# One program for all stages of a four-layer network, with a reordered handover to its last attention block

**Trace summary.** The page is one execution under the profiler, slowest core; times in us unless marked ns, Lnnn a source line. Parts: engine busy times, 40 slices in busy tenths (PEclk is TensorE's granted clock), DMA queues, the critical chain, the costliest instruction groups (busy, mean ns, idle before and its releaser), DMA issues. The chain is left out here.

```text
span 512.6 us, 15860 instructions; the slowest of 8 cores (507.3 to 512.6 us)
## 1 busy us (share of the span) xinstructions
PE 463.9 (91%) x6463; PEld 325.3 (63%) x6463; DVE 376.4 (73%) x1391; ACT 311.7 (61%) x534; POOL 294.2 (57%) x429
## 2 busy tenths in 40 slices
PE   6789999999979998879886479899999999999995
PEld 4456776777746775352441247688778778777783
DVE  7897888888768874234326749688888888898762
ACT  1557887777757774452521036577777777778871
POOL 5677688666636431170810368677777777776331
PEclk9998999999989999999979579799999999999998
DMA  6418300000000000060520000000000000000000
GB/s 132 124 14 194 56 3 1 3 1 3 3 2 2 3 2 1 19 173 9 133 65 1 0 2 2 3 13 16 13 14 14 14 14 23 17 15 14 14 13 24
DMA packets 15323, 14.94 MB, mean 29 GB/s; under 512 B 10160, under 2 KB 14036, under 8 KB 14932
## 3 DMA queue, kind: packets, MB, share of 16 engines
q1 hardware_dynamic: 11884, 11.08, 8.8%
q0 software_dynamic: 1536, 2.50, 2.0%
q10 hardware_dynamic: 1832, 0.37, 0.4%
HBM read 6.38 MB, written 2.41 MB: 17 GB/s over the span
## 5 line engine op out<-in xcount | busy, mean ns | idle before, releaser
L692 POOL TENSOR_TENSOR first_prob<-first_prob,first_row_max 128x512 f32<-128x512 f32 (+1 forms) x39 | 38.5, 994 | 36.0 <-DVE first_row_max L821 35.7
L685 POOL TENSOR_TENSOR last_rstd<-last_moments,minus_half 98x4 f32<-98x4 f32 x32 | 32.7, 1021 | 46.0 <-DVE last_moments L776 46.0
L692 POOL TENSOR_TENSOR last_prob<-last_prob,last_row_max 128x392 f32<-128x392 f32 x48 | 40.8, 851 | 20.4 <-DVE last_row_max L821 20.4
L714 POOL TENSOR_SCALAR last_xn<-last_x_all,last_moments,last_rstd 98x96 f32<-98x96 f32 x64 | 44.5, 706 | 1.7
L685 POOL TENSOR_TENSOR first_rstd<-first_moments,minus_half 128x4 f32<-128x4 f32 (+1 forms) x26 | 25.7, 988 | 34.6 <-DVE first_moments L776 34.6
L512 PE MATMUL last_bank<-last_xn_t,last_w 128*128 128x392 f32 x96 | 44.0, 549 | 1.2 <-ACT last_xn_t L596 1.2
L1425 POOL DMA_DIRECT2D conv_down<-conv_front x48 | 23.8, 504 | 31.6 <-ACT conv_front L1377 31.6
L596 ACT ACTIVATE last_xn_t<-last_bank 96x392 f32<-96x392 f32 x32 | 15.8, 494 | 42.4 <-PE last_bank L374 42.4
L512 PE MATMUL first_bank<-first_xn_t,first_w 128*128 128x512 f32 (+1 forms) x78 | 39.8, 603 | 1.3 <-ACT first_xn_t L596 1.3
L522 PE MATMUL last_bank<-last_w,last_hid_t 128*98 128x96 f32 x384 | 36.9, 253 | 0.0
L596 ACT ACTIVATE last_prob_t<-last_bank 128x392 f32<-128x392 f32 x48 | 23.1, 505 | 21.1 <-PE last_bank L459 21.1
(11 more groups left out here) (222 smaller groups left out, 1223.2 us busy)
## 6 DMA issues: line engine op xcount, KB each, us to landing
conv_down<-conv_front SPq DMA_DIRECT2D x48, 50.8 KB, 2.5
conv_down<-conv_front POOLq DMA_DIRECT2D x48, 50.8 KB, 2.3
conv_w_hyper<-L_Wh SPq DMA_DIRECT2D x2, 1188.0 KB, 10.5
y<-last_y SPq DMA_DIRECT2D x16, 147.0 KB
first_x_all<-x SPq DMA_DIRECT2D x1, 1392.0 KB, 6.6
first_x_all<-x SPq DMA_DIRECT2D x1, 768.0 KB, 6.4
first_w<-L_w ACTq DMA_DIRECT2D x2, 144.0 KB
last_w<-L_w SPq DMA_DIRECT2D x2, 144.0 KB
```

The source lines that it names most:

```text
L685: pool.tensor_tensor(rstd[:, 0:n], moments[:, 5, 0:n], minus_half[0:TOKENS, 0:n], ALU.pow).then_inc(rstd_done, 1)
L692: pool.tensor_tensor(logits, logits, row_max[:, s, 0:2 * n].unsqueeze(2).to_broadcast([P, 2 * n, N]), ALU.subtract).then_inc(sub_done, 1)
L714: last = pool.tensor_scalar(xn1[:, t, :], tokens_of(j)[:, t, :], moments1[:, 3, t:t + 1], rstd1[:, t:t + 1], ALU.subtract, ALU.mult)
```

**Starting point.**

| | before |
|---|---|
| median of 3 timed runs | 518.97 us (515.67 to 552.3) |
| profiled execution, its own time | 514.66 us |
| its span on the slowest core | 512.6 us |
| spans of the 8 cores | 507.3 to 512.6 us |
| mean granted TensorE clock of the cores | 0.957 to 0.970 |
| TensorE, VectorE, ScalarE, GpSimd busy | 91%, 73%, 61%, 57% |
| the first attention block | up to about 209 us |
| the convolution pair | about 210 to 283 us |
| the last attention block | about 283 to 512.6 us |

**Computes.**

```python
def attention_block(x):                 # layers 0 and 3, windows rolled by the shift
    q, k, v = split(windows(layernorm(x)) @ qkv_w + qkv_b)          # 6 heads of 16
    a = softmax(q @ k.T * 16 ** -0.5 + rel_bias + shift_mask)
    x1 = x + merge((a @ v) @ proj_w + proj_b)
    return x1 + gelu(layernorm(x1) @ w1 + b1) @ w2 + b2             # 96 -> 384 -> 96

def dynamic_conv(x):                    # layers 1 and 2
    pf = relu(x @ W1.T + b1) @ W2.T + b2                            # 96 -> 32
    mwf = sum_pixels(softmax_over_pixels(pf @ mask_token.T).sum(masks) * pf)
    conv_w = (mwf @ Wh.T + bh).reshape(32, 32, 3, 3)                # a filter per image
    xd = quick_gelu(conv3x3(quick_gelu(x @ Wd.T + bd), conv_w))
    return x + xd @ Wu.T + bu                                       # 32 -> 96
```

**Patch.** All three stages are written into one block and share the eight PSUM banks, so that engines pass from stage to stage by semaphores. The last block's SBUF buffers exist during the convolutions; the padding fills move from VectorE at the head of the last block to GpSimd behind the convolutions' transfers. The scratch of the convolutions lies in the last block's `x_all`. In the second convolution the order is both upper halves, then both lower halves. `up` and `add_up` wait and signal for each group of seven rows. The last `up` and `add_up` are issued inside the last block's first steps, GpSimd starts to cut quads when the upper halves are added, and VectorE normalises the first two quads (`EARLY`). Both images' halos are filled in step 0.

```diff
+class ConvTail:
+    def finish_up(self, pe):
+        self.up(pe, LAYERS - 1, *self.final)
+    def finish_adds(self, dve):
+        self.add_up(dve, LAYERS - 1, *self.final)
+    def wait_for_top(self, pool):
+        pool.wait_ge(self.up_added, ADDS * (LAYERS - 1) + IMAGES * GROUP)
+    def wait_for_all(self, eng):
+        eng.wait_ge(self.up_added, ADDS * LAYERS)
 # last attention block, TensorE step
-                if k < 0:
+            if k < 0 and (k > -3 or not from_image):
                 keep_warm(2, banks[1])
+            if k == -1:
+                before.wait_for_all(pe)
...
             if ahead and from_image:
                 take_x(k + 3)
+            if k == -3:
+                before.finish_up(pe)
 # GpSimd
             inverse_root(rstd1, moments1, var1_done, rstd1_done, j)
+            if from_image and j < EARLY:
+                return
...
             if ahead and from_image:
+                if k == -3:
+                    pool.wait_ge(pads_done, 4)
+                    before.wait_for_top(pool)
...
             if k == 0 and from_image:
-                fill_halo(pool, image, IMAGES - 1, halo_done)
+                before.wait_for_all(pool)
+                for i in range(IMAGES):
+                    fill_halo(pool, image, i, halo_done)
 # VectorE
+        def normalise1(j):
+            dve.wait_ge(rstd1_done, j + 1)
+            if j > 0:
+                dve.wait_ge(xn1_t_done, j)
+            for t in range(shape.tiles(j)):
+                last = dve.tensor_scalar(xn1[:, t, :], tokens_of(j)[:, t, :], moments1[:, 3, t:t + 1],
+                                         rstd1[:, t:t + 1], ALU.subtract, ALU.mult)
+            last.then_inc(xn1_done, 1)
...
             if further and (k + 2 > 0 or from_image):
                 ln1_stats(k + 2)
+            if k == -2:
+                before.finish_adds(dve)
+            if from_image and k + 2 in range(EARLY):
+                normalise1(k + 2)
...
         if not from_image:
             buffers.pad_ones(dve)
...
+        else:
+            dve.wait_ge(pads_done, 4)
         swin_steps(shape, step)
 # convolutions
+    def order(n):
+        if n == LAYERS - 1:
+            return [(b, g) for g in range(HALVES) for b in range(IMAGES)]
+        return [(b, g) for b in range(IMAGES) for g in range(HALVES)]
+    def up(pe, n, b, g):
+        use = use_of(n, b, g)
+        pe.wait_ge(mid_done, use + 1)
+        for c in range(GROUP):
+            if use > 0:
+                pe.wait_ge(up_added, GROUP * (use - 1) + c + 1)
+            pe.matmul(unit_ps[c][0:C, 0:UNIT], w_up[group(c), n, :], mid[group(c), b, g, :],
+                      start=True, stop=True).then_inc(up_done, 1)
-            if use > 0:
-                pe.wait_ge(up_added, GROUP * use)
-            for c in range(GROUP):
-                last = pe.matmul(...)
-            last.then_inc(up_done, 1)
 # end of the convolutions' GpSimd program
-            pool.wait_ge(up_added, ADDS * (LAYERS - 1) + UNITS)
-            fill_halo(pool, image, 0, halo_done)
+        last_buffers.pad_ones(pool)
+        last_buffers.pad_zeros(pool)
+        last_buffers.pad_sums(pool)
 # network
+        block = ctx.enter_context(nc.Block())
```

More of the change, by code:

```diff
@@ L1 @@
 from contextlib import ExitStack
+import math
 import numpy as np
@@ L238, in swin_block @@
+def swin_block(nc, block, banks, name, weights, buffers, consts, x_in, image, y_out, later, before):
     shape = weights.shape
@@ L248, in swin_block @@
     MASKS_AT = 8
+    EARLY = 2
     FULL = N == SLOT
     from_image, to_image = x_in is None, y_out is None
[L252 to L387, removed]
[L388 to L923 removed]
@@ new lines, in swin_block @@
+    v_ps = v_bank[:, 0:TILES * C].rearrange("p (t e s d) -> p t e s d", t=TILES, e=2, s=SLOTS)
+    proj_ps, mlp_ps, x_ps = by_channel(proj_bank), by_channel(mlp_bank), by_channel(x_bank)
+    LOADS = [(0, 1), (1, 5), (5, QUADS)]
+    x_loaded = [sem(f"x_loaded{i}") for i in range(len(LOADS))] if not from_image else None
+    if from_image:
+        halo_done = sem("halo_done")
+        x_cut, x_taken, x_copied = sem("x_cut"), sem("x_taken"), sem("x_copied")
+    stats1_done, stats2_done = sem("stats1_done"), sem("stats2_done")
@@ new lines, in swin_block, with _, load_x @@
+    h_done, gelu_done = sem("h_done"), sem("gelu_done")
+    b2_added, mlp_done, y_done = sem("b2_added"), sem("mlp_done"), sem("y_done")
+    if to_image:
+        y_taken, y_placed = sem("y_taken"), sem("y_placed")
+    y_stored = [sem(f"y_stored{i}") for i in range(2)] if not to_image else None
+    @block.sync
+    def _(sp):
+        def load_x(n):
+            windows = slice(TILES * LOADS[n][0], min(TILES * LOADS[n][1], shape.windows))
+            sp.dma_start(x_all[:, windows, :], x_in[:, windows, :]).then_inc(x_loaded[n], DMA)
+        if not from_image:
+            load_x(0)
+            weights.load_qkv(sp, weights.qkv_parts[0::2])
+            weights.load(sp, weights.parts[0::2])
+            load_x(1)
+            weights.load_rel(sp)
+            for n in range(2, len(LOADS)):
+                load_x(n)
+        later.load(sp)
+        if not to_image:
+            for j in range(QUADS):
+                n = shape.tiles(j)
+                sp.wait_ge(y_done, j + 1)
+                sp.dma_start(y_out[:, TILES * j:TILES * j + n, :], y[j % 2][:, 0:n, :]
+                             ).then_inc(y_stored[j % 2], DMA)
+            for i in range(2):
+                sp.wait_ge(y_stored[i], DMA * len(range(i, QUADS, 2)))
@@ new lines, in _, with copy, xn1_t_copy, key_copy @@
+    @block.scalar
+    def _(act):
+        def copy(dst, src, scale=1.0):
+            return act.activation(dst, src, ACT.Copy, scale=scale)
+        def xn1_t_copy(j):
+            n = shape.tiles(j)
+            act.wait_ge(xn1_t_done, j + 1)
+            if j < 1:
+                act.wait_ge(pads_done, 1)
+            copy(xn1_t[0:C, 0:n, :, 0:N], by_token(xn1_bank, n)[0:C]).then_inc(xn1_t_copied, 1)
+        def key_copy(j):
+            n = shape.tiles(j)
+            act.wait_ge(k_done, j + 1)
+            if j == 0:
+                act.wait_ge(pads_done, 2)
+            if j == 0 and not from_image:
+                act.wait_ge(weights.loaded, DMA * len(weights.parts))
+            for e in range(2):
+                last = act.activation(k_t[0:C, e, 0:n], by_token(k_bank, n)[0:C], ACT.Copy,
+                                      scale=head_mask[:, e:e + 1])
+            last.then_inc(k_copied, 1)
+        def query_copy(j):
+            n = shape.tiles(j)
+            act.wait_ge(q_done, j + 1)
+            copy(q_t[:, 0:n, :, 0:N], by_token(q_bank, n)[0:C], HEAD_DIM ** -0.5).then_inc(q_copied, 1)
+        def exp(j, s):
+            probs = prob[s][:, 0:shape.tiles(j), :, 0:N]
+            act.wait_ge(sub_done, SLOTS * j + s + 1)
+            act.activation(probs, probs, ACT.Exp).then_inc(exp_done, 1)
+        def prob_t_copy(j, s):
+            n = shape.tiles(j)
+            act.wait_ge(pt_done, SLOTS * j + s + 1)
+            copy(prob_t[s][:, 0:n, :, 0:N], by_slot(pt_bank[s], n)[:, :, :, 0:N]).then_inc(pt_copied, 1)
+        def att_t_copy(j):
+            n = shape.tiles(j)
+            act.wait_ge(att_t_done, j + 1)
+            copy(att_t[0:C, 0:n], by_slot(att_bank, n)[0:C, :, :, 0:N]).then_inc(att_t_copied, 1)
+        def xn2_t_copy(j):
+            n = shape.tiles(j)
+            act.wait_ge(xn2_t_done, j + 1)
+            copy(xn2_t[0:C, 0:n], by_token(xn2_bank, n)[0:C]).then_inc(xn2_t_copied, 1)
+        def gelu(j, i):
+            n = shape.tiles(j)
+            act.wait_ge(h_done, 3 * j + i + 1)
+            act.activation(hid_t[:, i, 0:n], by_token(h_bank[i], n), ACT.Gelu).then_inc(gelu_done, 1)
+        def step(k):
+            prev, here, after, further = (0 <= k + n < QUADS for n in (-1, 0, 1, 2))
+            if after:
+                query_copy(k + 1)
+            if prev:
+                xn2_t_copy(k - 1)
+                gelu(k - 1, 0)
+            if here:
+                att_t_copy(k)
+            if prev:
+                gelu(k - 1, 1)
+            if further:
+                xn1_t_copy(k + 2)
+            if prev:
+                gelu(k - 1, 2)
+            if after:
+                exp(k + 1, 0)
+            if further:
+                key_copy(k + 2)
+            if after:
+                exp(k + 1, 1)
+                exp(k + 1, 2)
+                for s in range(SLOTS):
+                    prob_t_copy(k + 1, s)
+        if not from_image:
+            weights.load_qkv(act, weights.qkv_parts[1::2])
+            weights.load_table(act)
+            weights.load(act, weights.parts[1::2])
+        swin_steps(shape, step)
@@ L926 @@
+    return Stage(y_placed if to_image else None, QUADS)
 DOWN = 32
@@ L1124, in fold_on_dve, with finish_up, finish_adds, wait_for_top @@
         pass
-def dyn_conv_pair(nc, image, consts, weights):
+    def finish_up(self, pe):
+        pass
+    def finish_adds(self, dve):
```

(255 more changed lines are left out.)

1348 lines of the change are left out of this document (571 added, 777 removed).

**Outcome.** Faster: a run takes 2.8% less time than it did.

| | before | after |
|---|---|---|
| median of the timed runs | 519.04 us (4 runs) | 503.38 us (502.71 to 504.96, 4 runs) |
| ratio to before | | 0.9724, 95% interval 0.967 to 0.9777 |
| profiled execution, its own time | 514.66 us | 502.71 us |
| span of the slowest core | 512.6 us | 500.6 us |
| spans of the 8 cores | 507.3 to 512.6 us | 494.4 to 500.6 us |

The ratio leaves out one disturbed run of before (552.3 us), which the medians contain.

What follows compares the result with a forecast made beforehand. A serial chain, not TensorE's work, was taken to bind the handover. Gains 12.1 + 1.5 + 1 less 0.7, about 14 off the profiled 514.7, gave 500.7; timed runs slightly higher, hence 502.5 us, range 497 to 508.

Steps and rivals of the forecast that it cites:

- the handover: From VectorE's last adds in the second convolution to the last block's first turned normalised quad: 13.2 us shrink to about 1.1, gain 12.1.
- serial chain: Between second convolution and last block: last adds, paddings, copy, statistics, inverse root and normalisation in sequence bind, not TensorE's work; 282.86 to 296.10.
- small terms: Outside the stage change: 1.5 us gained in first convolution and barrier, perhaps 1 from TensorE's clock, about 0.7 lost to halo fill.
- the last adds would end where they did: End of second convolution: quad 0's copy and statistics cost VectorE about 2 us, group-wise waits close gaps of 1.12 us.
- the fills on GpSimd cost nothing: Padding fills moved from VectorE lie on GpSimd, which waits 18.50 us before its halo copy.
- a collision with VectorE: GpSimd fills collide with VectorE's filter work, end late; with VectorE's first-step order delaying attention, about 524 us; slower chance 0.03.
- the normalisation: Behind the last adds, normalising the first quad takes 1.04 us on VectorE instead of 2.71 us on GpSimd.
- the first convolution and the missing barrier: Closing the same gaps between adds in the first convolution, and one barrier less, give about 1.5 us.
- the clock: TensorE's granted clock was 0.70 in the stretch after the stage change; a shorter pause gives back perhaps 1 us.
- the second halo fill: On GpSimd in step 0 of the last block: costs about 0.7 us, 0.35 per copy, two copies an image.

**Why the prediction was right.**

**The cause.** The kernel became faster (503.38 us after 519.04) because the handover from the second convolution to the last attention block lost 12.2 us: from VectorE's last add into the image to the first normalised quad on TensorE it took 13.2 us on each of the eight cores before, and 1.0 us on each after. The prediction took that stretch for a serial chain of padding fills, copy, statistics and normalisation and put its gain at 12.1 us, forecasting 502.5 us in all. Runs that undid one part each show that it is one chain with several links: with the padding fills alone put back on VectorE the kernel took 510.09 us, with the head start of quad 0 taken back 506.63 us, and with the fills alone moved 509.32 us.

**The sum, and some luck in it.** The prediction took 14 us off the profiled execution (514.66 us): 12.1 for the handover and about 1.8 for the small terms together. The profiled execution of the changed kernel took 502.71 us, so 12.0 came off, no more than the handover gave. In the mean of the eight cores the span went from 510.1 to 498.7 us: the handover gave 12.2, the stretch from the filter pass to the last add 0.4, the start of the last block's work behind the handover 0.6 and the first block with the barrier behind it 0.4, while the convolutions up to the filter pass grew by 0.6 and the rest of the last block by 1.5. So all that is not the handover, put at a gain of 1.8 us, came to a loss of about 0.8. The forecast of the time was near all the same, because it put the timed runs 1.8 us above the profiled one and they lay 0.7 above: by chance this second error took back half of the first. And of the 15.7 us between the medians 4.4 are the distance of the old kernel's median from its own profiled execution; timed again, the old kernel had a median of 517.29 us.

**That the last adds would end where they did.** The head start puts copy and statistics of quad 0, about 2 us, before VectorE's last adds; the prediction set against it the gaps of 1.12 us between the groups of adds, closed by waits for each group of rows. Right: from the start of the filter pass to the last add it is 17.6 us on every core, after 17.3 to 19.5 before (mean 18.0). With the head start taken back it was 15.6 us in the mean: the work for quad 0 cost 2.0 us, and the group waits with the new order of the halves gave 2.4. The gaps did not close wholly, though: in the trace they became 0.73, 0.97 and, with the work for quad 0 between them, none.

**That the fills on GpSimd cost nothing.** The prediction let them fall into GpSimd's wait of 18.5 us, and named a collision with VectorE as the way to a slower kernel. None shows on the slowest core: they ran for about 6 us during the making of the filters, ended 9.3 us before GpSimd's next work, and VectorE's filter additions beside them took as long as before. By lines (busy time and mean ns of one), the kernel before:

```profile
L1482 DVE TENSOR_TENSOR conv_w_conv<-conv_unit_ps,conv_w_hyper 96x48 f32<-96x48 f32 x4 | 0.7, 225 | 1.6 <-PE conv_unit_ps L1297 1.6
```

and the kernel after:

```profile
L1585 DVE TENSOR_TENSOR last_x_all<-bank,conv_w_hyper 96x48 f32<-96x48 f32 x4 | 0.7, 224 | 1.0 <-PE bank L1408 1.0
```

They took 225 and 224 ns. From the convolutions' first product to the second filter pass the quickest cores took 52.1 us with the fills on GpSimd, and 52.1 with the fills back on VectorE. The Trainium skill says so too ("SBUF — State Buffer", Who interferes with whom): a VectorE instruction with at most one input in SBUF, outside the two-port modes, does not contend with GpSimd; the trace agrees, as one of the two inputs here lies in PSUM.

**The term that was mis-sized: the normalisation.** The prediction had the normalisation behind the last adds either way, 2.71 us on GpSimd before and 1.04 on VectorE after, which makes the move worth 1.7 us. With that part alone put back on GpSimd the first quad came about 0.86 us later on every core, and a single run took 503.95 us, near the 503.38 of the whole change. VectorE must finish the last adds before it normalises, while GpSimd can start right behind the root. The sum came out all the same, because the prediction compared the two ends of the stretch and did not add the links.

**The links do not add.** Putting the fills back into the whole change costs 6.8 us, all of it ahead of the last adds, but moving them without the rest, in one block, gains 5.0 in the handover. In the kernel before, cutting and turning quad 0 ran beside the fills and cost nothing:

```profile
283.15 1.76 POOL L702 COPY last_x_t<-image 96x98 f32<-96x98 f32 x8 [6.16 <-POOLq L1134]
...
283.32 0.90 DVE L908 MEMSET last_xn_t<- 128x512 f32 x2 [0.46 <-PEq L1134]
...
285.02 0.85 PE L389 MATMUL last_bank<-ident,last_x_t 96*98 96x96 f32 x4
```

The fills ended at 289.9. Once they were gone, cutting and turning set the time of the copy: with the fills alone moved, it came 2.1 us after the last add and ended a wait of 2.08 us on TensorE.

**The small terms.** For the first convolution and the missing barrier the prediction had 1.5 us. The two traces show about 0.9: the first convolution's adds span 12.34 us instead of 12.89 on every core, and between the last write of the image and the first product of the convolution lie 0.3 us instead of 0.65 on the slowest cores. Cores whose clock was 1.00 up to the second filter pass show part of it: they took 52.1 us from the convolutions' first product to that pass, after 52.7. But six of the eight cores fell below the full clock on the way (four had 0.50 from 230 to 235 us) and took 53.4 to 55.1 us, where all cores before took 52.7 to 54.0; in the mean nothing was left of the gain. For the clock it had 1 us: from the first turned quad to the first bias addition the cores take 7.3 to 8.9 us after 7.5 to 8.7, a gain of about 0.5 in the mean. For the second halo fill in the block's first step it had a loss of 0.7 us: from the first bias addition to GpSimd's first subtraction of the next quad it is 11.10 us instead of 10.43, and GpSimd works without a pause there. That fits, and so does the rest of the block: cores whose clock did not fall in it took 203.9 us from the first bias addition to the end, after 203.1 to 203.3 before. No run put the halo back.

**What to carry to other kernels.**

At a change of stages, follow the chain from the last result to the first full use of the next stage, and ask of each link which engine could do it sooner, beside the old stage. Do not price a link by its own duration: what ran beside it in its shadow becomes the next link, and an engine that is quicker at the work may be later at it, when its queue holds other work first. So undo one part of the whole and also do one part alone: the two answers (here 6.8 and 5.0 us for the fills) differ by what the links hide of each other. And check the small terms one by one: a sum can come out near with several of them wrong.

**What the runs showed of the hardware.**

Cores with the same program and the same handover differ by up to 6 us, and much of it goes with where TensorE's granted clock fell. In the changed kernel core 1 takes 203.9 us from the first bias addition to its end, core 3 takes 208.5. Windows of core 1 (length, busy time per engine, then granted clock):

```profile
310.00:315.00 5.00, 5.00 (x50) 3.34 (x40) 4.51 (x13) 4.67 (x8) 4.44 (x9) 1.00 0.00 0
...
480.00:494.00 14.00, 8.33 (x69) 6.64 (x67) 4.12 (x17) 3.06 (x7) 2.01 (x2) 1.00 0.07 22
```

and of core 3:

```profile
310.00:315.00 5.00, 4.70 (x60) 3.03 (x61) 4.83 (x14) 2.77 (x4) 5.00 (x10) 0.68 0.00 0
...
480.00:494.00 14.00, 10.49 (x66) 7.24 (x63) 4.70 (x22) 5.06 (x9) 3.00 (x3) 0.83 0.04 12
```

Core 3 fell from the full clock (2.4 GHz) to the half one (1.2 GHz) for part of the first of these windows, behind a pause of TensorE that ended with 1.87 us of waiting for VectorE's normalisation; core 1 had the same wait of 1.87 us just before (TensorE busy 3.13 of the 5 us from 305 to 310, core 3 3.43) and kept the clock. At the end of the block core 3 fell again. The eight cores of the changed kernel sort by this: core 1 fell in neither place; three cores fell at the end alone and took 206.7 to 206.8 us; the four that fell in both took 208.4 to 208.5. In the kernel before the same three groups took 203.1 to 203.3, 206.1 to 206.2 and 207.8 to 207.9 us. No run set the clock, so how much of the 4.6 us is the clock itself and how much what it pushes out of step stays open. Since the slowest core is the metric, this spread can hide effects under 1 us in the time, while the distance from the last add to the first turned quad agrees between the cores of a run to 0.03 us.

GpSimd filled the two value buffers as fast as VectorE: 1.52 us there and 1.59 on VectorE. But its normalisation (one tile and two numbers per partition) took 2.70 us a quad against 1.04. The Trainium skill ("GPSIMD Engine Reference", 4.1 Engine selection) has one-input operations at roughly line rate on GpSimd; the fills, which read no tile, were as fast there, but the normalisation, which reads one, was not, and the measurement decides.
